# One stacked product for features and sums in the unweighted convolutions, and counts stored in four transfers

## The diff under test

Three things are different.

1. The features fill rows 0 to 63 and the aggregated sums rows 64 to 127 of one tensor, `xT`, widened by 112 columns to hold the whole window. One matmul over 128 rows with the stacked weights `bothT` replaces the two accumulated ones. The row of ones is gone; the bias is added by VectorE from a tensor that holds it on all partitions, ahead of the ReLU, as an operation of its own.
2. The rows of the sums are cleared by GpSimd (once after the first weighted sum, once after the first convolution's products) instead of by VectorE behind its split of the features.
3. The counts of a block are stored by four transfers of 13, 12, 12 and 12 node blocks. Transfer q of a block waits until q further units of counts have been made, so that the four are issued one unit apart; for the last block all are issued together. The load of the codes now stands between the stores of a pair's two blocks.

```diff
+STORES = [(0, 13), (13, 25), (25, 37), (37, NB)]
...
+            def store_counts(i, h, b, last=False):
+
+                for q, (lo, hi) in enumerate(STORES):
+                    sp.wait_ge(adj_made, i * (4 * GU) + ((2 * h + b + 1) * GU + (0 if last else q)))
+                    sp.sem_inc(sp_ok, 1)
+                    at = slice(4 * i + 2 * h + b, 4 * i + 2 * h + b + 1) if isinstance(i, int) else bass.ds(i * 4 + (2 * h + b), 1)
+                    sp.dma_start(adj_d[at, :, lo * P:hi * P].rearrange("b p x -> (b p) x"),
+                                 adj[:, b, lo:hi, :].rearrange("p a s -> p (a s)")).then_inc(adj_stored[b], 16)
+
             def pair(n, i, h, more=True):
 
                 if n == 0:
-                    for b in range(2):
-                        sp.wait_ge(adj_made, i * (4 * GU) + (2 * h + b + 1) * GU)
-                        sp.sem_inc(sp_ok, 1)
-                        at = slice(4 * i + 2 * h + b, 4 * i + 2 * h + b + 1) if isinstance(i, int) else bass.ds(i * 4 + (2 * h + b), 1)
-                        sp.dma_start(adj_d[at].rearrange("b p x -> (b p) x"), adj[:, b, :, :].rearrange("p a s -> p (a s)")).then_inc(adj_stored[b], 16)
+                    store_counts(i, h, 0)
                 if more:
...
+                if n == 0:
+                    store_counts(i, h, 1, isinstance(i, int) and 2 * i + h == NDB - 1)
...
-            nc.gpsimd.memset(xT[F:F + 1, :], 1.0).then_inc(ones_back, 1)
+            nc.gpsimd.memset(xT[F:P, :], 0.0).then_inc(acc_zero, 1)
+            pool.wait_ge(mm_psum, NMG)
+            nc.gpsimd.memset(xT[F:P, :], 0.0).then_inc(acc_zero, 1)
...
                             if k % GU == 0 and not (fixed and i == 0 and h == 0):
-                                act.wait_ge(adj_stored[b], i * 32 + 16 * h)
+                                act.wait_ge(adj_stored[b], i * (32 * len(STORES)) + 16 * len(STORES) * h)
...
-            def products(n, weights, more):
+            def products(n):
...
-                        nc.tensor.matmul(o, xT[0:F + 1, j * P:(j + 1) * P], weights, start=True, stop=False)
-                        mm = nc.tensor.matmul(o, acc[0:F, j * P:(j + 1) * P], more, start=False, stop=True)
+                        mm = nc.tensor.matmul(o, xT[:, j * P:(j + 1) * P], bothT[:, n, :], start=True, stop=True)
...
-                    nc.tensor.matmul(pb[2 + o][0:F, 0:P], rowsum[:, o % 2, :], place[:, o, :], start=True, stop=True).then_inc(placed, 1)
+                    nc.tensor.matmul(pb[2 + o][F:P, 0:P], rowsum[:, o % 2, :], place[:, o, :], start=True, stop=True).then_inc(placed, 1)
...
-                    win = acc[0:F, bass.ds(first, WIN)]
-                    nc.vector.tensor_tensor(win, pb[2 + o][0:F, 0:P], win, ALU.add).then_inc(merged, 1)
+                    win = xT[F:P, bass.ds(first, WIN)]
+                    nc.vector.tensor_tensor(win, pb[2 + o][F:P, 0:P], win, ALU.add).then_inc(merged, 1)
...
-                link(nc.vector.memset(acc, 0.0))
+                dve.wait_ge(acc_zero, n + 1)
...
+                    x = X[:, lo:hi, :]
+                    nc.vector.tensor_tensor(x, p, biases[:, u - 1, :].unsqueeze(1).to_broadcast([P, hi - lo, F]), ALU.add).then_inc(mm_read, 1)
+                    dve.wait_ge(mm_read, (u - 1) * NMG + g + 1)
                     if u == 1:
-                        nc.vector.tensor_scalar(X[:, lo:hi, :], p, 0.0, None, ALU.max).then_inc(mm_read, 1)
+                        link(nc.vector.tensor_scalar(x, x, 0.0, None, ALU.max))
                     else:
-                        nc.vector.scalar_tensor_tensor(V[:, lo:hi, :], p, 0.0, V[:, lo:hi, :], ALU.max, ALU.add).then_inc(mm_read, 1)
+                        link(nc.vector.scalar_tensor_tensor(V[:, lo:hi, :], x, 0.0, V[:, lo:hi, :], ALU.max, ALU.add))
```

More of the change, by code:

```diff
@@ L126, in gnn @@
         pads = [(src_pad, src), (dst_pad, dst), (ety_pad, etype), (ew_pad, eweight)]
-        space = sb("space", [P, 41276])
+        space = sb("space", [P, 41388])
         X = sb("X", [P, NB, F])
@@ L136, in gnn @@
         U = space[:, 25840:34988]
-        xT = space[:, 34988:41276]
+        xT = space[:, 34988:34988 + NP + WIN]
         ident = sb("ident", [P, P])
@@ L166, in gnn @@
         hidw = sb("hidw", [F, LAYERS, F + 1])
-        rootw = sb("rootw", [F, 2, F + 1])
+        rootw = sb("rootw", [F, 2, F])
         relsw = sb("relsw", [F, 2, F])
@@ L170, in gnn @@
         hidT = sb("hidT", [F + 1, LAYERS, F])
-        rootT = sb("rootT", [F + 1, 2, F])
-        relsT = sb("relsT", [F, 2, F])
+        bothT = sb("bothT", [P, 2, F])
+        biases = sb("biases", [P, 2, F])
         prevc = sb("prevc", [P, 1], I32)
@@ L326, in gnn @@
         adj_stored = [sem("adj_stored0"), sem("adj_stored1")]
-        ones_back = sem("ones_back"); split_ready = sem("split_ready"); adj_loaded = [sem("adj_loaded0"), sem("adj_loaded1")]
+        acc_zero = sem("acc_zero"); split_ready = sem("split_ready"); adj_loaded = [sem("adj_loaded0"), sem("adj_loaded1")]
         cast_act = sem("cast_act"); cast_dve = sem("cast_dve"); applied = sem("applied"); row_ready = sem("row_ready")
@@ L373, in _ @@
                 for i, (r, rel, b) in enumerate([(W1_root, W1_rel, b1), (W2_root, W2_rel, b2)]):
-                    sp.dma_start(rootw[:, i, 0:F], r).then_inc(loaded, 16)
-                    sp.dma_start(rootw[:, i, F:F + 1], b.unsqueeze(1)).then_inc(loaded, 16)
+                    sp.dma_start(rootw[:, i, :], r).then_inc(loaded, 16)
+                    sp.dma_start(biases[:, i, :], b.partition_broadcast(P)).then_inc(loaded, 16)
                     sp.dma_start(relsw[:, i, :], rel).then_inc(loaded, 16)
@@ L539, in apply_loads @@
                     if n == 0:
-                        sp.wait_ge(adj_stored[h], 16 * NDB)
+                        sp.wait_ge(adj_stored[h], 16 * len(STORES) * NDB)
                         sp.wait_ge(summed, NDB)
@@ L654, in _ @@
             for h in range(2):
-                pool.wait_ge(adj_stored[h], 16 * NDB)
+                pool.wait_ge(adj_stored[h], 16 * len(STORES) * NDB)
             pool.wait_ge(summed, NDB)
-            nc.gpsimd.memset(xT[F:F + 1, :], 1.0).then_inc(ones_back, 1)
+            nc.gpsimd.memset(xT[F:P, :], 0.0).then_inc(acc_zero, 1)
+            pool.wait_ge(mm_psum, NMG)
+            nc.gpsimd.memset(xT[F:P, :], 0.0).then_inc(acc_zero, 1)
         @block.scalar
@@ L801, in _ @@
                     for h in range(2):
-                        act.wait_ge(adj_stored[h], 16 * NDB)
+                        act.wait_ge(adj_stored[h], 16 * len(STORES) * NDB)
                 copy_xt(0, NB)
@@ L826, in _ @@
             for l in range(2):
-                mm = nc.tensor.transpose(pb[5][0:F + 1, (LAYERS + l) * F:(LAYERS + l + 1) * F], rootw[:, l, :], ident[0:F, 0:F])
+                mm = nc.tensor.transpose(pb[5][0:F, (LAYERS + l) * F:(LAYERS + l + 1) * F], rootw[:, l, :], ident[0:F, 0:F])
             for l in range(2):
@@ L1188, in _ @@
                 pe.wait_ge(merged, (n + 1) * NRB)
-                if n == 0:
-                    pe.wait_ge(ones_back, 1)
-                products(n, rootT[:, n, :], relsT[:, n, :])
+                products(n)
             pe.wait_ge(x_ready, 2 * LAYERS + 5)
@@ L1258, in _ @@
             link(nc.vector.tensor_copy(hidT[:, :, :], pb[5][0:F + 1, 0:LAYERS * F].rearrange("p (l c) -> p l c", c=F)))
-            link(nc.vector.tensor_copy(rootT[:, :, :], pb[5][0:F + 1, LAYERS * F:(LAYERS + 2) * F].rearrange("p (l c) -> p l c", c=F)))
-            link(nc.vector.tensor_copy(relsT[:, :, :], pb[4][0:F, 128:128 + 2 * F].rearrange("p (l c) -> p l c", c=F)))
+            link(nc.vector.tensor_copy(bothT[0:F, :, :], pb[5][0:F, LAYERS * F:(LAYERS + 2) * F].rearrange("p (l c) -> p l c", c=F)))
+            link(nc.vector.tensor_copy(bothT[F:P, :, :], pb[4][0:F, 128:128 + 2 * F].rearrange("p (l c) -> p l c", c=F)))
             dve.wait_ge(consts, 6)
```

## The program it belongs to

```python
# second network: attention, out = sum over edges of a[e] * x[src[e]]
# third network
def _graph_conv(h, src, dst, n, W_root, W_rel, b):
    agg = jax.ops.segment_sum(h[src], dst, num_segments=n)
    return h @ W_root.T + agg @ W_rel.T + b
h = relu(_graph_conv(x, src, dst, n, W1_root, W1_rel, b1))
out = relu(_graph_conv(h, src, dst, n, W2_root, W2_rel, b2))
x = _layernorm(x + out)
# fourth network
messages = x[src] * edge_weights[:, None]
out = segment_sum(messages, tgt, num_segments=n)
```

## Baseline

| what | value |
|---|---|
| median of 3 runs | 4938.74 us |
| profiled execution, its time / its span | 4902.4 us / 4900.6 us |
| TensorE busy (matmul) | 3921.1 us, 80% of the span |
| VectorE busy | 3512.9 us, 72% |
| ScalarE busy | 2093.4 us, 43% |
| GpSimd busy | 905.6 us, 18% |
| chain that ended last: TensorE / VectorE / issue | 69% / 11% / 7% |
| stores of counts (L514) | 74 transfers of 784.0 KB |
| DMA queue that carries instructions | 10.81 MB |

### Profiler output for the unedited kernel

One profiled execution on the slowest core, in us unless ns is written; L12 is line 12 of the kernel. 1 busy time (PEld: TensorE's weight loads), 2 busy tenths in 40 slices (PEclk: granted clock), 3 DMA queues, 4 the chain that ended last, 5 costly groups with the idle time before them and its releaser, 6 DMA issues.

```text
span 4900.6 us, 236239 instructions
## 1 busy us (share of the span) xinstructions
PE 3921.1 (80%) x108223; PEld 3185.6 (65%) x108223; DVE 3512.9 (72%) x4267; ACT 2093.4 (43%) x2437; POOL 905.6 (18%) x809
## 2 busy tenths in 40 slices
PE   5532957859368588888888886999999799999997
PEld 4531856848358466666666665997898566666665
DVE  5875676877758877777777766553554699999997
ACT  5201112010010477767667764662564245544453
POOL 0565757534422410000000000000000000000000
PEclk9975786959669799999999998997999699999998
DMA  6751443616225111111111113552553000000000
GB/s 159 246 142 30 117 139 84 183 58 174 63 63 171 47 53 54 53 54 53 47 54 53 54 51 100 178 179 79 171 177 125 5 10 11 10 10 11 10 11 17
DMA packets 208019, 404.97 MB, mean 83 GB/s; under 512 B 106418, under 2 KB 126132, under 8 KB 207268
## 3 DMA queue, kind: packets, MB, share of 16 engines
q1 hardware_dynamic: 181672, 383.04, 24.9%
q0 software_dynamic: 25472, 10.79, 1.1%
q10 hardware_dynamic: 184, 0.08, 0.0%
HBM read 287.83 MB, written 110.03 MB: 81 GB/s over the span
## 4 chain that ended last, share of the span: by engine, by line
PE 69%; DVE 11%; issue 7%; POOL 3%; ACT 3%; DMA 1%; DVEq 0%; ACTq 0%; SPq 0%
PE psum L1110 19%; PE psum L1083 15%; PE psum L1150 13%; PE psum L910 10%; PE psum L1071 4%; POOL heads_d L602 2%; PE psum L878 2%; POOL gath L610 1%; DVE space L1637 1%; PE psum L991 1%; PE psum L992 1%; PE psum L852 1%; ACT space L759 1%; PE psum L1159 1%; DVE space L1422 1%
## 5 line engine op out<-in xcount | busy, mean ns | idle before, releaser
L764 ACT COPY space<-psum 128x784 f32<-128x784 f32 x1184 | 966.1, 816 | 627.4 <-PE psum L1083 625.4
L1083 PE MATMUL psum<-space 64*128 64x49 bf16 x56832 | 986.7, 184 | 179.1 <-issue 149.1
L1083 PEld LDWEIGHTS psum<-space 64*128 64x128 bf16 x56832 | 851.6, 94 | 389.2 <-issue 279.1
L1110 PE MATMUL psum<-space,X 128*64 128x256 f32 x7252 | 1039.2, 396 | 14.8 <-issue 12.2
L1637 DVE TENSOR_TENSOR space<-space 128x2352 bf16<-128x2352 bf16 x592 | 814.3, 1376 | 0.0
L910 PE MATMUL psum<-table,space 128*128 128x56 bf16 x24300 | 674.8, 189 | 118.7 <-DVE space L1292 77.8
L910 PEld LDWEIGHTS psum<-table,space 128*128 128x128 fp8e4 x24300 | 660.7, 96 | 132.8 <-issue 116.6
L1631 DVE TENSOR_TENSOR space<-space,V 128x2048 bf16<-128x2048 bf16 x592 | 720.9, 1218 | 0.0
L1150 PE MATMUL psum<-space 128*128 128x192 bf16 x7252 | 627.3, 247 | 23.8 <-DVE space L1733 23.8
L1150 PEld LDWEIGHTS psum<-space 128*128 128x128 bf16 x7252 | 593.9, 98 | 49.4 <-issue 48.8
L1289 DVE TENSOR_REDUCE space<-psum 128x1512 f32 (+1 forms) x300 | 518.5, 1731 | 137.5 <-PE psum L910 132.6
(11 more groups left out here) (284 smaller groups left out, 2892.8 us busy)
## 6 DMA issues: line engine op xcount, KB each, us to landing
space<-adj_d SPq DMA_DIRECT2D x148, 784.0 KB, 4.2
space<-onehots SPq DMA_DIRECT2D x240, 432.0 KB
adj_d<-space SPq DMA_DIRECT2D x74, 784.0 KB, 3.6
onehots<-space SPq DMA_DIRECT2D x60, 432.0 KB, 3.2
space<-digit_rows SPq DMA_DIRECT2D x60, 378.0 KB
space<-cw_d SPq DMA_DIRECT2D x37, 160.0 KB, 2.3
cw_d<-space SPq DMA_DIRECT2D x4, 1184.0 KB, 13.3
heads_d<-spread,heads_at POOLq DMA_INDIRECT x280
```

Source lines behind the costliest of these rows:

```text
L764: nc.scalar.copy(A[:, h, :, b * P:(b + 1) * P].rearrange("p a (w s) -> p w a s", w=2)[:, :, :, c:c + UC], psum[:, 2 + 2 * (k % 2):4 + 2 * ...
L1083: mm = nc.tensor.matmul(psum[:, 2 + 2 * (k % 2) + w, c * NB:(c + 1) * NB], ohlo[lo:hi, ring, col // 2, :, col % 2], ohw[lo:hi, ring, r, co ...
L1110: mm = nc.tensor.matmul(pb[6][half:half + F, 0:2 * P], X[:, a, :], A[:, 1 - h, a, :], start=(a < 2), stop=(a >= NB - 2))
```

## A guess before measuring

The prediction took TensorE to set the pace in the first weighted sum and the convolutions' products to be pure TensorE time on the path. 4939 - 90 - 59 - 11 = 4779 us, predicted as 4780 us, range 4715 to 4860 us.

## Timing with the edit

New time over old: 0.974, so faster.

| | time (us) | ratio to the kernel before |
|---|---|---|
| before, with the runs taken beside the changed kernel | 4939.32 median | 1 |
| changed kernel | 4804.12 median (4799.78 to 4811.96) | 0.974 (0.9703 to 0.9777) |

The kernel is 2.6% faster, about 128 us (0.026 x 4939). The forecast was 4780 us within 4715 to 4860 us. One run of the kernel before, of 10597.13 us, was disturbed and is left out of the ratio.

A forecast was written before the change was run, and what follows sets the result against it.

The forecast's parts named there:

- the stores: First weighted sum: TensorE's idle at "issue" (116.3 and 21.6 us) follows whole stores; quarter stores give about 90 us back.
- the products: Both convolutions: each keeps 98 of 196 passes at 0.31 us, saving 30 us each; 59 us in the sum.
- the clearing: Clearing of the sums, 5.39 us on VectorE ahead of TensorE, goes to GpSimd, which has time for it: 11 us.
- The bias on VectorE: Convolutions: one more VectorE operation per group, hidden but for the last, about 0.5 us each time.
- the example of a store: First weighted sum: a 784 KB transfer issued at 2487.30 us, TensorE then standing 1.14 us in the middle of a group.
- The feared loss: Each store piece disturbs instruction supply like a whole store: 244 us added, 5113 us; slower by over 1% had chance 0.02.

## Afterwards

### Why the prediction was right in its sum and wrong in its terms

The forecast was 4780 us, from 90 us for the stores, 59 us for the products and 11 us for the clearing. The kernel took 4804.12 us, 0.974 (0.9703 to 0.9777) of the time before, so 128 us less and not 160. The main share was forecast for the wrong part.

**The main cause** of the gain is the convolutions' part. With the stores left whole and only the stacked product, the bias and the clearing changed, the kernel ran at 0.982 (0.9794 to 0.9846) of the time before, about 88 us less. The four stores alone gave 0.9913 (0.9883 to 0.9943), about 43 us. The forecast had the order the other way round.

**The products were under-sized.** It was taken that a pass over 128 rows costs what one over 65 or 64 does, 0.31 us, so that half the passes save 30 us in each convolution. That condition was true, at another price: in the trace of the kernel before, 65-row products that stand by themselves, in the attention's stage, start 0.213 us apart. In the trace of the changed kernel passes over 128 rows are 0.21 us apart too, and from the first product to the last output it takes 26.3 us in the first convolution (60.3 before) and 21.6 us in the second (59.8 before), 34 and 38 us less. About 21 us of a convolution's gain is the half of the passes (98 x 0.21) and about 19 us the shorter pass (196 x 0.095, with 0.308 and 0.213 unrounded). The granted clock was 0.50 before and after. With as many passes as before, all over 128 rows or all over 64 rows, a pass took 0.21 us too (143 and 142 in 30 us). The change took away an alternation of two products, of 65 and 64 rows and from two pairs of tensors, and the forecast had taken its price as the price of a pass. Whether the rows or the tensors make the alternation dear isn't isolated by a run; nine steps to another tensor, from 65 to 128 rows, took 0.213 us and speak against the tensors.

**The clearing was right once in two.** Before each convolution's blocks the clearing of 5.39 us and 1.4 us of idle ahead of it left VectorE: 21.1 us became 14.7 us from the finished features to the first block in the first, and 21.2 became 15.1 us in the second. That GpSimd "has time for it" missed what it does to VectorE. In the second clearing, which starts at 3360.90 us, the ReLU begun at 3361.24 us took 5.36 us and not 0.43 us, so that next to nothing was left of that half. With this clearing cut to one column, in a kernel whose products ran twice over 64 rows, the ReLU took 0.43 us, and the stretch from GpSimd's start to the next block 16.2 us and not 21.5 us. With the clearing left and the products run twice over 128 rows it took 5.13 us, so the passes aren't the reason. The Trainium skill, SBUF — State Buffer, "Who interferes with whom", says that copy, cast and tensor_scalar can run in a mode of two ports, and that in it VectorE contends with GpSimd for a shared pair of ports, which whoever issues first holds for its whole instruction. The trace agrees: the ReLU, a tensor_scalar begun 0.34 us behind the clearing, ends 0.27 us after it (3366.60 and 3366.33 us). The mode itself stands in no row.

**The bias on VectorE** was hidden as forecast: an addition of 0.69 us and a ReLU of 0.43 us stand in each 3.41 us of TensorE.

**The stores were over-sized, and this step failed.** It was taken that TensorE's idle in the first weighted sum, 138 us at the pair and count products, comes of instructions queued behind whole stores, and that 90 us come back; how the 90 come out of the 138 wasn't worked out. The four stores gave 43 us (28 to 58 us). What waits was named rightly: every wait at "issue" of this stage ends 1.13 to 1.62 us after the packet of an instruction fetch, in all kernels. What makes it wait was not. With 64 KB of a block's 784 KB stored, 108.8 us of idle stay of the 154.3 us that the changed kernel has with whole stores put back (all three products counted). Whole stores only lengthen some of the waits: 11 and 16 are over 1.75 us in the two kernels with whole stores, and none in those with split ones. The stage took 1331.6 and 1332.0 us with whole stores, 1298.2 to 1314.4 us in four traces with staggered ones and 1281.3 us with hardly any bytes, and the whole kernel ran 51 us shorter with hardly any bytes than with whole stores (0.9717 and 0.982 of the time before), so that cutting the stores up could not be expected to give 90 us.

Two readings of the trace before led there. The idle that a row prints in brackets lies ahead of its instruction, and the example of a store was read the other way:

```profile
2485.91 0.44 PE L1083 MATMUL psum<-space 64*128 64x49 bf16 x21
```

TensorE stood still from 2486.35 to 2487.49 us, the store was issued at 2487.30 us and its first packet started at 2488.14 us, so this wait wasn't the store's. No other packet of the stores' queue had started since 2484 us, and an instruction packet had ended at 2486.07 us. And the second weighted sum, with 2.7 us of such idle, was taken to show what the stage is without stores. It gets its instructions as often (3.90 us a packet), but with hardly any bytes stored the first sum still waited 108.8 us. What else sets the two apart stays open. The feared loss, 1.1 us for each of 222 further transfers, didn't come: the kernel with split stores was the faster one.

With the four transfers issued at once the kernel ran at 0.9771 (0.9755 to 0.9788), against 0.982 (0.9794 to 0.9846) with one, so part of the gain comes of splitting alone. Whether spacing adds to it isn't settled, nor where the part of the 43 us lies that the stage doesn't show in single traces (17 to 33 us there).

**Why the sum held:** the stores gave 47 us less than forecast, the convolutions' part 18 us more (88 against 70). The two errors have nothing to do with each other; that the sum came within 24 us is luck.

### What to carry to other kernels

A pass's price is read from its neighbours too: a stream that alternates between two products of 65 and 64 rows cost half again as much as a uniform one (0.31 against 0.21 us here), so stacking them to one shape paid twice. Idle at "issue" that sits beside a transfer isn't caused by it until the idle has been read with the transfer nearly gone, or in its distribution; here 70% stayed, and the trace before already had half of its 150 us at fetches with no store's packet near. The idle in a row's brackets comes before the row: subtract it from the start and ask what had begun by then. Work given to an idle GpSimd isn't free when VectorE is held up beside it, as the ReLU here: look at VectorE's durations at just that moment.

### What was not expected of the hardware

- Float32 passes of 64 columns at the granted clock of 0.50 are 0.21 us apart when all have 128, all 65 or all 64 rows, and 0.31 us when products of 65 and of 64 rows, from two pairs of tensors, alternate.
- A VectorE operation of 0.43 us took 5.36 us beside a clearing of 5.43 us on GpSimd that had begun 0.34 us earlier.
- TensorE's unrolled instructions come 16 KB at a time, each 3.85 to 4.01 us in this stage, and every wait at "issue" ends 1.13 to 1.62 us after such a packet has ended. About 109 us of such waits are in a stage of 1281 us whose stores move next to no bytes, and 2.7 us in 1000 us of the second weighted sum, where the packets come each 3.90 us.
